# Image loads moved from SyncE's queue to ScalarE's own queue in a gated-convolution kernel

## Chip, cores and metric

The kernel runs on the 8 cores of one Trainium2 chip, each on its own share of the batch; no core talks to another. The metric is device microseconds of the slowest core. Times in the trace are counted from the first instruction of a core's program.

## What is computed

The input x has 64 images of 256 channels and 56 x 56 pixels (float32), 8 images for each core. Cut to what matters, the reference is

```python
g = group_norm(x)                    # 32 groups of 8 channels, over 8 x 56 x 56 values
y = mean(g, axis=1).reshape(64, 3136)
y = relu(y @ W1.T)                   # 196 hidden units
y = sigmoid(y @ W2.T)                # 3136 gate values for each image
y[the 1568 smallest of each image] = 0
out = x + y                          # the same gate added to all 256 channels
```

So every image is loaded, summed and squared for its group statistics, turned into 3136 mean pixels, and, for two images at a time (a pair), into gates. The median of each gate is searched for, and the masked gate is added to the image, which is stored.

## The kernel before

One core has 8 images, n = 0 to 7, in four pairs. SBUF has six slots for whole images (3.2 MB each), so images 0 to 5 have a slot from the start, and images 6 and 7 reuse the slots of 0 and 1. An image is loaded and stored in two halves of 28 rows (h = 0, 1); each half has a semaphore. Image 4's first half is written (4,0) in this document, and so on.

Every engine works through a list that is written out by hand, in order, and waits at a task until its semaphores have come:

- **SyncE (SP)** issues all transfers: two tables of constants, the four halves of images 0 and 1, W1 and W2, then the eight halves of images 2 to 5 (line 277). After that come, for each pair, the stores of its first image as parts of it are added, the loads of a later image into the slot that those stores free (`load_anew`), and the stores of its second image. In pair 0 the order is: stores of image 0 (four, of 784 KB), loads of image 6, stores of image 1, loads of image 7.
- **TensorE (PE)**: `sums` (S, line 325) sums an image's channels into row sums, and is the task that waits for a half image to be loaded (line 319); `pilot` (M0, line 340) and `means` (M) bring statistics to all channels; `var` (V, line 307 as recorded) sums the squares; `to_pixels` (X, lines 371 and 374) makes the mean pixels; `first_layer` (L1, line 399) and `second_layer` (L2, line 428) are the two matrix products of a pair; `totals` (T, line 436) counts over partitions for the search of the median; `spread` (line 459) spreads pieces of the masked gate over partitions; `keep_clock` (W, line 471) multiplies nothing of use.
- **ScalarE (ACT)**: `sum_rows` (R, line 533) reads the sums of one half image, `keep_pilot` (U0, lines 538 and 539), `keep_means` (U), `keep_sums` (C, line 554), `square` (Q, line 571, eight parts for each image from image 2 on), `variance_of` (V, line 580), `keep_pixels` (K, line 588), `relu`, `sigmoid` (Z, line 608: the gate of a pair is made), `split`, and `copy_spread` (G). It issues no transfers.
- **VectorE (DVE)** does the statistics of images 0 and 1, the search (lines 786 to 818) and most of the additions to the images (line 729); **GpSimd (POOL)** makes the coefficients of an image from its variance (`coefficients`, lines 666 to 674) and does the other additions.

Two orders matter below. On PE the part of the list around image 5 is: L1 of pair 1, M(4), S of (5,0) in two tasks with the small product `hidden_units` between them, L2 of pair 1, V(4), the first S of (5,1), M0(5), the first count T(1,0) of pair 1's search, the second S of (5,1). On ACT, around the places of the change, the list is R(3,0), Q(2,6), U0(3), Q(2,7), Q(3,0), V(2), and later R(4,0), V(3), R(4,1), U0(4), Q(4,0 and 1), K(3).

PE's M0(4) stands behind a wait for the variance V(3), as both use one PSUM bank (`take_bank`), and X(3) waits for POOL's coefficients, which wait for V(3).

Of the kernel before, what the change touches and what calls it, by code (L numbers as in the profile page):

```python
# [14 lines left out]
CUT = PIXELS // 2  # L15
EPS = 1e-5
SLOTS = 6
# [53 lines left out]
def gate_kernel(nc, x, w1, w2, table, count_table, out):  # L71
    images = x.shape[0]
    pairs = images // 2
    x_v = x.rearrange("n (p t) h w -> n p t (h w)", p=P)
    out_v = out.rearrange("n (p t) h w -> n p t (h w)", p=P)

    with ExitStack() as ctx:
        def sb(name, shape, dtype=F32):
            return ctx.enter_context(nc.sbuf_tensor(name, shape, dtype))
# [4 lines left out]
        def sem(name):  # L84
            return ctx.enter_context(nc.semaphore(name))

        xs = sb("xs", [P, SLOTS, 2, PIXELS])
# [77 lines left out]
        loaded = [[sem(f"loaded_{i}_{h}") for h in range(2)] for i in range(SLOTS)]  # L165
# [45 lines left out]
        def adds_before(pair, i):  # L211

            pooled = sum(len(on_pool[p]) for p in range(pair)) + sum(j in on_pool[pair] for j in range(i))
            return pair * ADDS + i - pooled, pooled

        def rows_until(n, h):

            return n + 1 if n < EARLY else EARLY + 2 * (n - EARLY) + h + 1

        def copy_of(pair, i):  # L220


            _, pooled = adds_before(pair, i)
            single = adds_before(pairs - 2, 0)[1] + 1
            if pooled < single:
                return gate_copy[:], False, pooled
            order, places = pooled - single, CHUNKS * QUARTERS * HIDDEN // PIECE
            place = order % places * PIECE
            weights_flat = w1_sb[:].rearrange("p c n -> p (c n)")
            return weights_flat[:, place:place + PIECE], True, max(0, pooled - places + 1) if order >= places else 0  # L230
# [4 lines left out]
        def cuts(pair, a):  # L235
            ends = store_ends[pair * 2 + a]
            return list(zip((0,) + ends[:-1], ends))

        def stores_of(pair, a, h):
            return sum(first // (PIECES // 2) == h for first, _ in cuts(pair, a))  # L240
# [3 lines left out]
        @block.sync  # L244
        def _(sp):
            def load(n, h):
                cols = slice(h * CUT, (h + 1) * CUT)
                sp.dma_start(xs[:, n % SLOTS, :, cols], x_v[n, :, :, cols]).then_inc(loaded[n % SLOTS][h], 16)  # L248

            def store(pair, a, h):  # L250
                for first, last in cuts(pair, a):
                    if first // (PIECES // 2) == h:

                        by_vector, pooled = adds_before(pair, a * PIECES + last)
                        sp.wait_ge(added, by_vector)
                        if pooled:
                            sp.wait_ge(pool_added, pooled)
                        n = pair * 2 + a
                        cols = slice(first * PIECE, last * PIECE)
                        sp.dma_start(out_v[n, :, :, cols],  # L260
                                     xs[:, n % SLOTS, :, cols]).then_inc(stored[n % SLOTS][h], 16)

            def load_anew(n, h):

                former = n - SLOTS
                sp.wait_ge(stored[n % SLOTS][h], 16 * stores_of(former // 2, former % 2, h))
                load(n, h)

            sp.dma_start(consts[:], table).then_inc(const_in, 16)
            sp.dma_start(count_consts[:], count_table).then_inc(const_in, 16)  # L270
            load(0, 0)
            load(0, 1)
            load(1, 0)
            load(1, 1)
            sp.dma_start(w1_sb[0:CHUNK], w1).then_inc(w1_in, 16)
            sp.dma_start(w2_sb[:], w2).then_inc(w2_in, 16)
            for n in range(2, SLOTS):
                load(n, 0)
                load(n, 1)
            for pair in range(pairs):  # L280
                anew = [(n, h) for n in (pair * 2 + SLOTS, pair * 2 + SLOTS + 1) if n < images for h in range(2)]
                store(pair, 0, 0)
                store(pair, 0, 1)
                for n, h in anew[:2]:
                    load_anew(n, h)
                store(pair, 1, 0)
                store(pair, 1, 1)
                for n, h in anew[2:]:
                    load_anew(n, h)

            for slot in range(SLOTS):
                for h in range(2):
                    stores = sum(stores_of(n // 2, n % 2, h) for n in range(slot, images, SLOTS))
                    sp.wait_ge(stored[slot][h], 16 * stores)
# [220 lines left out]
        def _(act):  # L515
# [2 lines left out]
            sc.preload_act_table(ACT.Sigmoid)  # L518
            last_unread = []

            def sum_rows(n, h=1):

                act.wait_ge(sums_made, 2 * n + h + 1)
                if n:

                    act.wait_ge(means_made, n)
                    act.wait_ge(*last_unread)
                last_unread[:] = rows_summed, rows_until(n, h)
                if n < EARLY:
                    sc.activation(unread.rearrange("p (b n) -> p b n", b=2), sums_ps[:, :, 0:PIECE],  # L530
                                  ACT.Copy, accum_out=row_sums[:, 0:1]).then_inc(rows_summed, 1)
                else:
                    sc.activation(unread[:, 0:PIECE], sums_ps[:, h, 0:PIECE],  # L533
                                  ACT.Copy, accum_out=row_sums[:, h:h + 1]).then_inc(rows_summed, 1)
# [96 lines left out]
            def run(tasks):  # L631
                for task, *args in tasks:
                    task(*args)

            R, U0, U, C, Q, V, K = sum_rows, keep_pilot, keep_means, keep_sums, square, variance_of, keep_pixels

            A, E, Z, D, G = parts, relu, sigmoid, split, copy_spread
            run([(R, 0, 1), (C, 0), (U, 0), (V, 0), (K, 0), (R, 1, 1), (C, 1), (U, 1), (V, 1), (K, 1), (A, 0),  # L640
                 (E, 0), (Z, 0), (D, 0, 0), (D, 0, 1), (R, 2, 0), (U0, 2), (Q, 2, 0, 3), (R, 2, 1), (C, 2), (U, 2),
                 (Q, 2, 3, 6), (R, 3, 0), (Q, 2, 6, 7), (U0, 3), (Q, 2, 7, 8), (Q, 3, 0, 1), (V, 2), (Q, 3, 1, 3),
                 (R, 3, 1), (Q, 3, 3, 4), (C, 3), (K, 2), (G, 0, 2), (U, 3), (Q, 3, 4, 6), (G, 0, 4), (Q, 3, 6, 8),
                 (R, 4, 0), (V, 3), (R, 4, 1), (U0, 4), (Q, 4, 0, 2), (K, 3), (C, 4), (Q, 4, 2, 5), (A, 1), (U, 4),
                 (Q, 4, 5, 6), (E, 1), (Q, 4, 6, 7), (R, 5, 0), (Q, 4, 7, 8), (Z, 1), (V, 4), (D, 1, 0), (U0, 5),
                 (Q, 5, 0, 1), (R, 5, 1), (D, 1, 1), (Q, 5, 1, 2), (C, 5), (K, 4), (Q, 5, 2, 3), (U, 5),
                 (Q, 5, 3, 8), (R, 6, 0), (V, 5), (U0, 6), (Q, 6, 0, 3), (K, 5), (Q, 6, 3, 4), (R, 6, 1), (C, 6),
# [8 lines left out]
        def _(pool):  # L656
# [29 lines left out]
            def add(pair, i):  # L686

                pool.wait_ge(copied, adds_before(pair, i)[1] + 1)
                a, c = divmod(i, PIECES)
                values = xs[:, (pair * 2 + a) % SLOTS, :, c * PIECE:(c + 1) * PIECE]  # L690
                copy, _, _ = copy_of(pair, i)
                gate = copy.unsqueeze(1).to_broadcast([P, 2, PIECE])
                nc.gpsimd.tensor_tensor(values, values, gate, ALU.add).then_inc(pool_added, 1)  # L693
# [155 lines left out]
```

## Time and profile before

| what | value |
| --- | --- |
| median of 3 runs | 205.28 us (205.0 to 205.28) |
| profiled execution, slowest core (core 7) | span 203.2 us |
| spans of all 8 cores | 197.3 to 203.2 us |
| busy: PE, DVE, ACT, POOL | 70%, 59%, 43%, 28% of the span |
| HBM read, written | 30.80 MB, 25.69 MB (278 GB/s over the span) |

For the profiled execution only its span is on record, 203.2 us on the slowest core; the runs' median lies 2.1 us above that. The busy shares are means over stages that differ: in the first 50 us the core waits mostly for its loads, in the last 20 us for its stores, and in between ACT, PE and DVE hand each other work in the fixed orders above. What a change in the middle costs is read from the chain of waits there, not from these shares.

### The profile page before, as it was taken

The page shows a single profiled execution, that of the slowest core. Times are in us where ns is not written, and L with a number is a line of the kernel's source. Part 1 is how long each engine was busy: PE and PEld are TensorE (multiplying, and loading weights), DVE is VectorE, ACT ScalarE, POOL GpSimd, SP SyncE. Part 2 cuts the span into 40 slices and gives each one's busy share as a digit, 9 for nine tenths or more (in the row PEclk, how much of TensorE's full clock was granted, in tenths as well). Part 3 has the DMA queues.
Part 4 walks back from the last instruction along what each step waited for, and adds up shares of the span by engine and source line. Part 5 has one row for each costly group of instructions (what it writes and reads, how often), then busy time and mean ns, then how long its engine had stood idle before and what let it go on. Part 6 is the DMA issues. An engine that isn't in the chain of part 4 may idle for free.

```text
span 203.2 us, 3356 instructions; the slowest of 8 cores (197.3 to 203.2 us)
## 1 busy us (share of the span) xinstructions
PE 141.8 (70%) x1251; PEld 62.4 (31%) x1251; DVE 119.8 (59%) x328; ACT 88.1 (43%) x225; POOL 57.0 (28%) x58
## 2 busy tenths in 40 slices
PE   0789869480889869999999899979889501127300
PEld 0223425350323316265352744235453100001000
DVE  0078854000046693894187477799788899889500
ACT  2003021010048995997899868589502620002100
POOL 0000101000030040720130203793206999009920
PEclk9979999878599995797999759999999955555555
DMA  5999999998999999996999989999703783708996
GB/s 99 316 309 327 338 220 219 222 227 180 403 303 307 338 335 324 355 404 217 258 319 396 270 214 336 409 347 345 296 0 133 294 363 163 316 0 299 364 356 248
DMA packets 12785, 56.72 MB, mean 279 GB/s; under 512 B 782, under 2 KB 2318, under 8 KB 12558
## 3 DMA queue, kind: packets, MB, share of 16 engines
q1 hardware_dynamic: 12768, 56.49, 85.1%
q8 instruction: 10, 0.16, 0.3%
q14 instruction: 7, 0.06, 0.1%
HBM read 30.80 MB, written 25.69 MB: 278 GB/s over the span
## 4 chain that ended last, share of the span: by engine, by line
PE 28%; DMA 23%; DVE 17%; ACT 15%; POOL 6%; issue 3%; SPq 2%; POOLq 1%; ACTq 0%; DVEq 0%
DMA w_sb<-w 23%; ACT marks L571 11%; PE net_bank L428 7%; PE sums_ps L325 5%; PE spread_ps L459 5%; DVE marks L786 4%; DVE small L788 4%; PE net_bank L399 4%; POOL xs L693 4%; DVE xs L729 3%; PE stat_bank L374 3%; ACT marks L533 2%; SPq L248 1%; POOL small L669 1%; DVE small L797 1%
## 5 line engine op out<-in xcount | busy, mean ns | idle before, releaser
L571 ACT ACTIVATE marks<-xs,small 128x784 uint8<-128x784 f32 x48 | 45.6, 950 | 1.3
L786 DVE TENSOR_SCALAR_CACHE_REDUCE marks<-gates,small 128x392 uint8<-128x392 f32 x40 | 24.8, 621 | 33.2 <-ACT gates L608 31.9
L729 DVE TENSOR_TENSOR xs<-xs,spread_ps 128x784 f32<-128x784 f32 x42 | 38.4, 966 | 8.2 <-PE spread_ps L459 8.0
L325 PE MATMUL sums_ps<-xs,consts 128*32 128x392 f32 x256 | 28.5, 540 | 4.8 <-DMA xs<-x 4.8
L471 PE MATMUL spread_ps<-count_consts 128*128 128x512 f16 x88 | 25.7, 425 | 4.7 <-DMA count_consts<-count_table 4.7
L693 POOL TENSOR_TENSOR xs<-xs,w_sb 128x784 f32<-128x784 f32 x14 | 25.4, 1841 | 11.4 <-ACT w_sb L629 11.4
L459 PE MATMUL spread_ps<-masks,count_consts 128*128 128x392 bf16 x64 | 21.3, 404 | 8.5 <-DVE masks L818 4.2
L740 DVE BATCH_NORM_STATS2 masks<-xs 128x6 f32<-128x392 f32 x32 | 15.4, 554 | 15.2 <-DMA xs<-x 15.2
L693 POOL TENSOR_TENSOR xs<-xs,gate_copy 128x784 f32<-128x784 f32 x8 | 14.9, 1864 | 25.5 <-ACT gate_copy L629 25.5
L428 PE MATMUL net_bank<-w_sb,hidden 98*32 98x392 f32 x128 | 14.9, 583 | 6.7 <-DMA w_sb<-w 6.7
L629 ACT COPY w_sb<-spread_ps 128x392 f32<-128x392 f32 x14 | 6.4, 490 | 28.9 <-PE spread_ps L459 28.9
L436 PE MATMUL count_bank<-count_consts,small 128*128 128x16 f16 x40 | 7.3, 183 | 14.7 <-DVE marks L786 14.5
L471 PE MATMUL net_bank<-count_consts 128*128 128x512 f16 x63 | 17.4, 387 | 0.0
L399 PE MATMUL net_bank<-w_sb,pixels 112*32 112x196 f32 x224 | 14.2, 419 | 2.7 <-DMA w_sb<-w 2.7
L669 POOL TENSOR_TENSOR small<-small,consts 128x1 f32<-128x1 f32 x8 | 5.2, 654 | 32.2 <-ACT small L577 31.7
L459 PEld LDWEIGHTS spread_ps<-masks,count_consts 128*128 128x128 bf16 x64 | 5.5, 106 | 28.0 <-DVE xs L729 17.6
L374 PE MATMUL stat_bank<-small,group_sums 128*112 128x4 f32 x112 | 14.1, 255 | 0.0
L666 POOL TENSOR_SCALAR small<-small 128x1 f32<-128x1 f32 x6 | 2.3, 385 | 40.4 <-ACT small L580 40.4
L788 DVE TENSOR_TENSOR small<-small,count_consts 128x1 int32<-128x1 int32 x40 | 13.6, 341 | 0.0
L374 PEld LDWEIGHTS stat_bank<-small,group_sums 128*112 128x112 f32 x112 | 13.6, 201 | 0.0
L471 PEld LDWEIGHTS spread_ps<-count_consts 128*128 128x128 f16 x88 | 8.1, 108 | 17.6 <-issue 8.6
L792 DVE SCALAR_TENSOR_TENSOR small<-count_bank,count_consts 128x16 int32<-128x16 f32 x40 | 6.8, 171 | 11.4 <-PE count_bank L436 11.4
(67 smaller groups left out, 144.9 us busy)
## 6 DMA issues: line engine op xcount, KB each, us to landing
xs<-x SPq DMA_DIRECT2D x16, 1568.0 KB, 28.2
out<-xs SPq DMA_DIRECT2D x18, 784.0 KB, 8.4
out<-xs SPq DMA_DIRECT2D x5, 1568.0 KB, 6.0
w_sb<-w SPq DMA_DIRECT2D x2, 2401.0 KB, 34.3
out<-xs SPq DMA_DIRECT2D x5, 392.0 KB, 3.5
out<-xs SPq DMA_DIRECT2D x1, 1176.0 KB, 6.5
consts<-table SPq DMA_DIRECT2D x1, 99.5 KB, 1.9
count_consts<-count_table SPq DMA_DIRECT2D x1, 89.5 KB, 3.5
```

The costliest lines, as they stand in the source:

```text
L325: last = t.matmul(sums_ps[32 * q:32 * q + 32, b, 0:PIECE], channel_to_rows, xs[:, n % SLOTS, t2, lo:lo + PIECE], start=t2 == 0, stop=t2 == 1)
L374: last = t.matmul(pixel_ps[:, k * QUARTERS:(k + 1) * QUARTERS], group_sums[:, k * CHUNK:(k + 1) * CHUNK], coef, start=False, stop=k == CHU ...
L399: last = t.matmul(parts_ps[32 * q:32 * q + 32, :], pixels[:, 2 * c:2 * c + 32], w1_sb[0:CHUNK, c, :], start=k == 0, stop=k == CHUNKS - 1)
L428: last = t.matmul(net_ps[32 * q:32 * q + 32, :], hidden[:, u, window:window + 2 * ROWS], w2_sb[:, u, lo:lo + PIECE], start=c == 0, stop=c ...
L459: t.matmul(spread_ps[j % SPREADS][:, 0:PIECE], wide(terms[:, 2 * c + a:2 * c + a + 1], P), upper(masks[:, pair % 2, :]), start=True, stop= ...
L471: t.matmul(unread_bank[:, :], before, before.unsqueeze(1).to_broadcast([P, 4, P]), start=True, stop=True)
L571: sc.activation(unread, xs[:, n % SLOTS, t2, lo:lo + CUT // 2], ACT.Square, bias=minus_shift[n % 2], accum_out=squares[n % 2][:, j:j + 1]) ...
L693: nc.gpsimd.tensor_tensor(values, values, gate, ALU.add).then_inc(pool_added, 1)
L729: v.tensor_tensor(values, values, gate, ALU.add).then_inc(added, 1)
L740: return v.bn_stats(stats[:, j * 6:j * 6 + 6], xs[:, n % SLOTS, t2, lo:lo + PIECE])
L786: v.tensor_scalar(ties, gate, value, None, ALU.is_lt, ALU.add, accum_out=below).then_inc(counted, 1)
L788: v.tensor_tensor(kept[:, ROWS:ROWS + 1], candidate, turn[:, k + 1:k + 2], ALU.bitwise_xor)
```

## The change

SP issues the loads of images 2 and 3 only. The loads of images 4 and 5 are issued by ACT, on its own queue: `load(4)` (two transfers of 1568 KB, no wait ahead of either) right behind R(3,0), and `load(5)` right behind R(4,0). Everything else keeps its place.

```diff
-            for n in range(2, SLOTS):
+            for n in range(2, 4):
                 load(n, 0)
                 load(n, 1)
...
+            def load(n):
+
+                for h in range(2):
+                    cols = slice(h * CUT, (h + 1) * CUT)
+                    act.dma_start(xs[:, n % SLOTS, :, cols], x_v[n, :, :, cols]).then_inc(loaded[n % SLOTS][h], 16)
+
...
-            A, E, Z, D, G = parts, relu, sigmoid, split, copy_spread
+            A, E, Z, D, G, I = parts, relu, sigmoid, split, copy_spread, load
...
-                 (Q, 2, 3, 6), (R, 3, 0), (Q, 2, 6, 7), (U0, 3), (Q, 2, 7, 8), (Q, 3, 0, 1), (V, 2), (Q, 3, 1, 3),
+                 (Q, 2, 3, 6), (R, 3, 0), (I, 4), (Q, 2, 6, 7), (U0, 3), (Q, 2, 7, 8), (Q, 3, 0, 1), (V, 2), (Q, 3, 1, 3),
...
-                 (R, 4, 0), (V, 3), (R, 4, 1), (U0, 4), (Q, 4, 0, 2), (K, 3), (C, 4), (Q, 4, 2, 5), (A, 1), (U, 4),
+                 (R, 4, 0), (I, 5), (V, 3), (R, 4, 1), (U0, 4), (Q, 4, 0, 2), (K, 3), (C, 4), (Q, 4, 2, 5), (A, 1), (U, 4),
```

## Rows read from the trace of the kernel before

**Rows 1.** The page's head: span of the slowest core.

```profile
span 203.2 us, 3356 instructions; the slowest of 8 cores (197.3 to 203.2 us)
```

**Rows 2.** The chain that ended last: start us, us, engine, tile, line.

```profile
70.29 1.04 ACT marks L571 x2
...
76.39 0.38 PE stat_bank L371 x2
...
88.24 0.34 PE stat_bank L371 x2
...
112.63 0.17 ACT small L580 x2
...
116.95 2.77 PE sums_ps L325 x16
119.84 3.27 PE net_bank L399 x56
```

**Rows 3.** Line 248 on SP, the issues of (4,0) and (5,1): ns, start; us to landing.

```profile
L248 SPq DMA_DIRECT2D xs<-x x1: 22116/22116/22116, 23.9 to 23.9; - x1
DMA to landing us min/median/max: 51.4/51.4/51.4
...
L248 SPq DMA_DIRECT2D xs<-x x1: 6432/6432/6432, 56.0 to 56.0; - x1
DMA to landing us min/median/max: 33.8/33.8/33.8
```

**Rows 4.** SP's timeline, 80 to 125 us: stores of image 0, loads of image 6.

```profile
82.07 5.44 SPq L260 DMA_DIRECT2D out<-xs  x4
94.80 3.96 SPq L248 DMA_DIRECT2D xs<-x  x2
```

**Rows 5.** Line 248 on SP, the issue of (6,0): ns, start; us to landing.

```profile
L248 SPq DMA_DIRECT2D xs<-x x1: 599/599/599, 94.8 to 94.8; - x1
DMA to landing us min/median/max: 9.2/9.2/9.2
```

**Rows 6.** ACT's timeline, 86 to 88 us: R(4,0), V(3), R(4,1).

```profile
86.08 0.50 ACT L533 ACTIVATE marks<-sums_ps 128x392 uint8<-128x392 f32 x1
...
86.57 0.17 ACT L580 ACTIVATE small<-stat_bank 128x8 f32<-128x8 f32 x1
...
87.24 0.50 ACT L533 ACTIVATE marks<-sums_ps 128x392 uint8<-128x392 f32 x1 [0.41 <-PE sums_ps L325]
```

**Rows 7.** PE's timeline: S of (4,0), of (4,1), of (5,0), of (5,1).

```profile
80.97 1.53 PE L325 MATMUL sums_ps<-xs,consts 128*32 128x392 f32 x8
...
85.16 0.87 PE L325 MATMUL sums_ps<-xs,consts 128*32 128x392 f32 x8
...
95.08 0.85 PE L325 MATMUL sums_ps<-xs,consts 128*32 128x392 f32 x7
...
99.73 0.84 PE L325 MATMUL sums_ps<-xs,consts 128*32 128x392 f32 x7
```

**Rows 8.** Busy by stretch: us, five engines, granted PE clock, DMA share, GB/s.

```profile
87.00:93.00 6.00, 6.00 (x62) 3.64 (x62) 6.00 (x8) 5.65 (x14) 0.98 (x3) 0.81 0.99 390
...
99.00:105.00 6.00, 5.89 (x71) 3.20 (x64) 3.76 (x15) 5.25 (x16) 2.87 (x5) 1.00 0.95 322
```

**Rows 9.** The same view, stretches of low and of full clock.

```profile
115.00:121.00 6.00, 6.00 (x45) 3.34 (x48) 3.29 (x14) 4.25 (x11) 0.00 (x0) 0.50 0.89 193
138.00:140.00 2.00, 2.00 (x20) 1.76 (x20) 1.93 (x7) 1.97 (x5) 1.66 (x1) 1.00 1.02 353
149.00:152.00 3.00, 2.56 (x58) 1.73 (x57) 2.90 (x7) 0.32 (x1) 0.00 (x0) 1.00 0.00 0
```

**Rows 10.** PE's timeline: X(5) at low clock; X(6), L1 at full clock.

```profile
114.38 2.54 PE L374 MATMUL stat_bank<-small,group_sums 128*112 128x4 f32 x14
...
138.04 1.52 PE L374 MATMUL stat_bank<-small,group_sums 128*112 128x4 f32 x14
...
149.03 2.53 PE L399 MATMUL net_bank<-w_sb,pixels 112*32 112x196 f32 x56
```

## The prediction

> **What bounds the kernel now.** I began with the page's head: the slowest core needs 203.2 us [rows 1]. No time is recorded for the profiled execution beyond this span; the runs' median, 205.28 us, lies 2.1 us above it, and I add what the change costs in the span to the median. No engine is busy all the time, so I read the chain of waits next [rows 2]. Around the places where ACT would issue loads it runs over ACT itself: at 70.29 us ACT squares image 2 directly behind R(3,0), the variance follows, POOL's coefficients, and at 76.39 X(2) on PE, behind which all of PE's list waits. At 88.24 the chain goes through X(3), which is released in the same way by V(3). From about 101 to 112.63 it is again ACT, with the squares of image 5, whose start needs M0(5) on PE, and M0(5) stands behind the first S of (5,1).
>
> Then the loads. On SP the issue of (4,0) began at 23.9 and that of (5,1) at 56.0; each waited long for room in the queue (22.1 and 6.4 us) and its data landed 51.4 and 33.8 us after, so (4,0) at 75.3 and (5,1) at 89.8 [rows 3]. PE begins the S of (4,0) at 80.97, of (4,1) at 85.16, of (5,0) at 95.08, of (5,1) at 99.73 [rows 7]: the loads of images 4 and 5 are some 5.7 to 10 us early and no engine waits for them. SP's next work, the stores of image 0, comes at 82.07 [rows 4], long after its last issue ended (62.5). So SP's blocked issues cost nothing, and there is nothing to win there.
>
> **The change, part by part.** *Removed from SP:* four issues. They hid in SP's idle time, so this is worth 0. *Added on ACT:* four issues and no wait. The nearest price is SP's own unblocked issue, 0.60 us [rows 5]; two make 1.2 us for a load. The ends: 0.6 us for a load if ACT's queue works on the issues while R (0.49 us from its start to V(3)'s [rows 6]) still runs, and 1.5 us if ACT needs a little more than SP. I take 1.2, because ACT's rows show one operation beginning only when the one before is nearly through.
>
> *Load 4, behind R(3,0).* Behind it in ACT's list stand the squares of image 2 and V(2), and for these wait POOL and X(2). ACT has no idle time there, so X(2) comes 1.2 us later and with it the rest of PE's list: +1.2. The data: issued at about 70.3, when the SP queue has nearly run dry. The load of (6,0), on an almost empty queue, landed 9.2 us after its issue [rows 5], so (4,0) lands at 79.5 and (4,1), 1.6 MB at 322 GB/s [rows 8] or 5.0 us behind it, at 84.5. Needed at 80.97 + 1.2 = 82.2 and 85.16 + 1.2 = 86.4 [rows 7]: in time by 2 us. The cover of 5.7 us has become thin, but costs 0.
>
> *Load 5, behind R(4,0).* R(4,0) stood at 86.08, V(3) directly behind at 86.57 [rows 6]; now at 87.3, then 1.2 us of issue, then V(3). X(3) waits for V(3) through POOL, so PE is late by 1.2 + 1.2 = 2.4 us from 88.24 on [rows 2]. R(4,1) had waited 0.41 us for PE [rows 6], which takes a little off ACT's own delay but nothing off V(3)'s. L1 and L2 of pair 1 follow on PE without a gap, so S of (5,0) would begin at 95.08 + 2.4 = 97.5 and S of (5,1) at 102.1.
>
> The data of image 5 now starts at 87.8 (86.08 + 0.5 + 1.2), where before it had almost landed, and it is not alone: the stores of image 0 (from 82.07 on [rows 4], now about 83.3, the last at about 88) no longer queue behind it, they run beside it. Alone, (5,0) lands at 87.8 + 9.2 = 97.0, of which 5.0 are transfer and 4.2 the way there and back, and (5,1) 5.0 later at 102.0: then both are just in time. That is the lower end. With the last two stores (1.6 MB) beside (5,0), 3.2 MB at the 390 GB/s of the mixed stretch [rows 8] take 8.2 us: (5,0) lands at 87.8 + 4.2 + 8.2 = 100.2, 2.7 late, and (5,1) at 105.2. The upper end: once the stores have landed, SP issues (6,0), earlier than the 94.80 of before [rows 4]; if it takes half of the engines from (5,1), that needs 10 us instead of 5.0 and lands at 110.2. I take 105.2, between the ends: the stores are issued at the same time for certain, while (6,0) stands behind them on SP's queue.
>
> Rows 4 and 8 show loads and stores behind each other on one queue only. The Trainium skill, "DMA: Bandwidth & Descriptors", section "Queues, rings and completion order", says that each DMA engine takes turns between the queues that it has work for, a packet at a time. A load's rows of 6272 bytes against a store's of 3136 would then give the load two thirds of 390 GB/s: by an estimate from it (5,0) lands at 98.2 and (5,1) at 104.4, and the sum would be 210.0 instead of 210.8.
>
> *The sum.* S of (5,1) begins at 105.2 instead of 99.73: +5.5 us, in which the 2.4 us of issue are contained. M0(5), T(1,0) and behind them the whole search of pair 1 and the squares of image 5 are behind this S, so all engines are late by this. Is it given back? After 101 the chain goes from engine to engine to the end without a wait for a load, and SP's loads of images 6 and 7 come earlier rather than later, but nothing on the path waited for them. So no: 205.28 + 5.5 = **210.8 us** (span about 208.7). Its own range is 208.5 to 215.8 (from (5,1) at 103 to 110.2).
>
> **The rivals.** *Only the issues cost.* If the loads of image 5 get most of the engines at once, they land in time, and 2 x 1.2 us remain: 207.7; with issues partly hidden 2 x 0.6: 206.5. For it speaks that "alone" (5,1) is just in time (102.0 against 102.1); against it, that the stores are there for certain.
>
> *No change.* ACT's queue hides the issues behind running work and the loads come in time, or, so that the change doesn't do what it says, ACT's issues reach the DMA engines so early that the loads are as early as before: 205.3. Against it: each load stands behind an R that waits for data of image 3 or for sums of image 4.
>
> *Faster, by PE's clock.* From 115 to 121 PE was granted 0.50 of its clock, the lower level of 1.2 GHz, after pauses in which it waited on ACT and POOL; it had 1.00 in 99 to 105 [rows 8, 9]. In that low stretch X(5) took 2.54 us against 1.52 for X(6) at 1.00, and L1 3.27 against 2.53, S of image 6 2.77 against two times 0.87 [rows 2, 7, 9, 10]: 1.0 + 0.7 + 1.1 = 2.8 us, all on the chain. If the shifted pauses keep the clock up there and the change costs less than 2.8 before it, the kernel is faster: with the hidden issues 205.28 + 1.2 - 2.8 = 203.7. It decides at a delay of 2.8 us; above that the low clock can only soften the loss. Nothing in the trace says why the pauses should become fewer: the change adds pauses.
>
> *Worse.* (5,1) shares with (6,0) and the pause of several us on PE brings another stretch at 0.50 behind it, by which X, S and L1 lost 2.8 us above: 215.8 + 2 to 3, about 218.
>
> **How the numbers follow.** A measurement of this kernel tells a difference of about 0.2% (0.4 us). Late image 5, as forecast: 0.60. Only the issues: 0.22. No change: 0.07. Faster by the clock: 0.05. Worse: 0.06. The range of 206.5 to 215.8 takes in the first two and leaves out 0.18. Faster 0.05, same 0.07, slower 0.88 (0.60 + 0.22 + 0.06).
>
> **What would show it.** In the profile of the changed kernel: ACT idle by about 1.2 us behind R(3,0) and R(4,0); X(2) at 77.6 and X(3) at 90.6; a new row of PE waiting for the loads of xs in S (line 325) between 97 and 106, some 3 us in all beyond the issues; the loads' time to landing 9 to 17 us on ACT's queue; M0(5) some 5.5 us later; from there to the end the same distances as before. Wrong it would be if line 325 waits for no load after 90 us (then the issues alone, or nothing, remain), if ACT's gaps are much over 1.2 us, or if the distance from M0(5) to the end has changed by more than 1 us.

## The result and the profile after

The changed kernel takes **220.34 us** (median of 4 runs, 218.81 to 221.69) against 205.14 us (204.76 to 205.28) for the kernel before on the same chip: a ratio of 1.073, with a 95% interval of 1.066 to 1.080. It is slower by 15.2 us. The forecast was 210.8 us with a range of 206.5 to 215.8. In some executions one die has a lower granted clock and the time is longer; ratios and intervals leave these out, medians and ranges take in all.

The page of the profiled execution (221.39 us; its slowest core is core 1) has these lines:

```profile
span 219.6 us, 3356 instructions; the slowest of 8 cores (209.8 to 219.6 us)
...
PEclk9999979666599997859955896999599995555555
DMA  5999999999982298999999997378800578344996
...
q1 hardware_dynamic: 11680, 50.07, 69.9%
q10 hardware_dynamic: 1088, 6.42, 8.2%
```

A slice is 5.5 us. SP's queue is q1, the new one q10. In the row DMA, two slices at about 66 to 77 us show a 2: in the middle of the kernel, where the transfer engines had been full, they now had almost nothing to do. Over the eight cores their share from 66 to 72 us was 0.14 to 0.39, before 0.98 to 1.00. The windows of core 1 show this stretch and the later ones; the columns are those of [rows 8]:

```profile
66.00:71.00 5.00, 4.62 (x56) 1.69 (x52) 3.51 (x17) 4.76 (x12) 0.00 (x0) 1.00 0.30 121
71.00:76.00 5.00, 3.53 (x33) 1.30 (x25) 3.17 (x17) 4.08 (x12) 0.00 (x0) 1.00 0.12 31
...
105.00:111.00 6.00, 0.88 (x20) 0.42 (x12) 0.71 (x3) 1.52 (x6) 1.93 (x4) 0.81 0.99 301
111.00:117.00 6.00, 5.48 (x37) 2.90 (x38) 1.05 (x5) 2.83 (x8) 0.38 (x1) 0.50 0.99 383
117.00:123.00 6.00, 6.00 (x39) 3.07 (x38) 2.99 (x15) 3.35 (x9) 0.55 (x1) 0.55 1.04 347
```

From 66 to 76 us the DMA share is 0.30 and 0.12. From 105 to 111 it is full again, and now PE is the one with nothing to do (busy 0.88 of 6 us). After that PE works, but at 0.50 and 0.55 of its clock, the lower level of 1.2 GHz for most of it.

PE's timeline says what it waited for (core 1, then the same line on core 7, the core that was slowest before):

```profile
101.09 0.87 PE L325 MATMUL sums_ps<-xs,consts 128*32 128x392 f32 x8 [1.62 <-DMA xs<-x]
...
105.66 0.23 PE L307 MATMUL stat_bank<-small,consts 128*32 128x8 f32 x8
111.52 1.53 PE L325 MATMUL sums_ps<-xs,consts 128*32 128x392 f32 x8 [5.64 <-DMA xs<-x]
```

```profile
98.40 1.53 PE L325 MATMUL sums_ps<-xs,consts 128*32 128x392 f32 x8 [6.30 <-DMA xs<-x]
...
101.95 3.97 PE L428 MATMUL net_bank<-w_sb,hidden 98*32 98x392 f32 x32
...
109.37 1.54 PE L325 MATMUL sums_ps<-xs,consts 128*32 128x392 f32 x8 [3.41 <-DMA xs<-x]
```

These are S of (5,0) and of (5,1), the answers to the last two lines of [rows 7]. On core 7, (5,0) moved from 95.08 to 98.40 and (5,1) from 99.73 to 109.37; both wait for their load, and S takes 1.53 us instead of 0.85 at the lower clock. Over the eight cores the mean start of S went from 92.3 to 98.7 us for (5,0) and from 97.3 to 109.0 us for (5,1).

ACT's timeline on core 1 shows the issues, and the chain of waits what came of them:

```profile
72.71 0.50 ACT L539 ACTIVATE marks<-sums_ps 128x392 uint8<-128x392 f32 x1
72.75 0.63 ACTq L525 DMA_DIRECT2D xs<-x  x1
...
73.41 0.61 ACTq L525 DMA_DIRECT2D xs<-x  x1
74.07 0.95 ACT L577 ACTIVATE marks<-xs,small 128x784 uint8<-128x784 f32 x1 [0.77 <-ACT marks L539]
...
87.96 0.55 ACTq L525 DMA_DIRECT2D xs<-x  x1
...
88.54 0.68 ACTq L525 DMA_DIRECT2D xs<-x  x1
...
89.26 0.18 ACT L586 ACTIVATE small<-stat_bank 128x8 f32<-128x8 f32 x1 [0.75 <-issue]
...
113.85 0.17 ACT L544 ACTIVATE small<-stat_bank 128x1 f32<-128x1 f32 x1 [6.78 <-PE stat_bank L307]
```

```profile
87.92 0.50 ACT marks L539
88.54 22.94 DMA xs<-x
111.52 1.53 PE sums_ps L325 x8
```

The issue begins 0.04 us after R, works beside it, and ACT is idle for only 0.77 and 0.75 us ahead of its next operation (0.77 to 0.79 us on the eight cores, and 0.75 to 1.45 us on the seven where nothing else held it up). The chain then goes from the second issue of image 5 through 22.94 us of transfer to S of (5,1): this one load is 10.4% of the span. ACT's line 544, the answer to U0, waits 6.78 us behind it.

**Where the 15 us arose.** I read, for each core of the profiled execution, when ACT begins a few fixed operations, and took the mean over the eight cores. Differences to the kernel before, in us:

| kernel | gate of pair 0 | U0(3) | V(3) | gate of pair 1 | U0(5) | V(5) | gate of pair 2 | end |
| --- | --- | --- | --- | --- | --- | --- | --- | --- |
| before, at | 56.1 | 70.3 | 85.2 | 97.3 | 98.8 | 110.0 | 125.8 | 200.8 |
| after | +0.5 | +1.2 | +1.0 | +8.3 | +12.1 | +14.8 | +13.8 | +14.9 |
| e1d | +1.4 | +2.3 | +2.4 | +3.5 | +3.5 | +4.2 | +3.3 | +2.9 |
| e2 | +1.0 | +1.9 | +8.3 | +8.9 | +8.9 | +9.1 | +8.4 | +8.7 |
| e4 | +0.8 | +0.7 | +0.7 | +2.6 | +3.3 | +9.8 | +8.6 | +11.7 |
| e5 | +0.2 | +0.9 | +0.5 | +10.2 | +10.1 | +10.1 | +9.4 | +9.1 |
| e6 | +1.6 | +2.4 | +2.0 | +2.0 | +2.6 | +4.9 | +4.1 | +7.9 |
| e7 | +0.2 | +1.3 | +1.1 | +8.7 | +12.3 | +12.5 | +12.2 | +12.9 |
| e8 | +0.9 | +3.5 | +3.4 | +3.2 | +3.2 | +4.0 | +3.2 | +3.5 |
| e9 | +0.1 | +3.6 | +3.2 | +3.3 | +3.3 | +3.5 | +3.0 | +3.5 |
| e11 | -0.4 | -0.4 | -0.1 | -0.2 | -0.2 | +2.7 | +2.4 | +3.2 |
| e12 | +1.2 | +1.2 | +1.3 | +1.3 | +1.3 | +1.8 | +1.6 | +2.7 |

e3 has no row, as its profiled execution was the longest of its four; e1c is the kernel of e1d. The gate of pair 0 is made before any effect of the change, so what stands in its column, -0.4 to +1.6 us, is scatter between executions; differences of that size in one profile prove nothing, and a row is best read against its own first column. In the changed kernel the loss comes in three places: by the gate of pair 1 (the wait for (5,0), and L2 at low clock), by U0(5) (the wait for (5,1)), and by V(5) (the low clock behind the pause). Nothing of it is given back.

### The profile page after: what moved, and what is told of

It is laid out like the page before. It is cut to its first block, busy times and chain, and to the rows that moved or that the text cites. A ratio compares the mean times of both kernels' runs of the same rounds, so it can differ in the third digit from the quotient of the medians.

```text
span 219.6 us, 3356 instructions; the slowest of 8 cores (209.8 to 219.6 us)
## 1 busy us (share of the span) xinstructions
PE 151.9 (69%) x1251; PEld 65.3 (30%) x1251; DVE 119.2 (54%) x328; ACT 88.8 (40%) x225; POOL 56.3 (26%) x58
## 4 chain that ended last, share of the span: by engine, by line
DMA 32%; PE 27%; DVE 16%; ACT 10%; POOL 5%; issue 2%; SPq 2%; POOLq 1%; ACTq 0%; DVEq 0%
DMA w_sb<-w 22%; DMA xs<-x 10%; ACT marks L577 8%; PE net_bank L428 5%; PE net_bank L471 5%; DVE marks L792 4%; PE sums_ps L325 4%; PE spread_ps L459 4%; PE stat_bank L374 3%; DVE small L794 3%; POOL xs L699 3%; DVE xs L735 3%; PE net_bank L399 2%; SPq L248 1%; ACT marks L539 1%
## 5 line engine op out<-in xcount | busy, mean ns | idle before, releaser
L325 PE MATMUL sums_ps<-xs,consts 128*32 128x392 f32 x256 | 30.7, 578 | 14.2 <-DMA xs<-x 14.2
L471 PE MATMUL spread_ps<-count_consts 128*128 128x512 f16 x88 | 26.5, 436 | 4.4 <-DMA count_consts<-count_table 4.4
L699 POOL TENSOR_TENSOR xs<-xs,w_sb 128x784 f32<-128x784 f32 x14 | 25.5, 1844 | 11.4 <-ACT w_sb L635 11.4
L746 DVE BATCH_NORM_STATS2 masks<-xs 128x6 f32<-128x392 f32 x32 | 15.4, 554 | 16.6 <-DMA xs<-x 16.6
L471 PE MATMUL net_bank<-count_consts 128*128 128x512 f16 x63 | 21.7, 466 | 0.0
L699 POOL TENSOR_TENSOR xs<-xs,gate_copy 128x784 f32<-128x784 f32 x8 | 14.9, 1862 | 22.7 <-ACT gate_copy L635 22.7
L428 PE MATMUL net_bank<-w_sb,hidden 98*32 98x392 f32 x128 | 15.2, 590 | 5.6 <-DMA w_sb<-w 5.6
L399 PE MATMUL net_bank<-w_sb,pixels 112*32 112x196 f32 x224 | 15.6, 448 | 2.1 <-DMA w_sb<-w 2.1
L374 PEld LDWEIGHTS stat_bank<-small,group_sums 128*112 128x112 f32 x112 | 14.2, 207 | 0.0
L325 PEld LDWEIGHTS sums_ps<-xs,consts 128*32 128x32 f32 x256 | 6.3, 117 | 22.5 <-DMA xs<-x 16.3
## 6 DMA issues: line engine op xcount, KB each, us to landing
xs<-x ACTq DMA_DIRECT2D x4, 1568.0 KB, 12.3
```

Of the source, the lines that this page charges most:

```text
L325: last = t.matmul(sums_ps[32 * q:32 * q + 32, b, 0:PIECE], channel_to_rows, xs[:, n % SLOTS, t2, lo:lo + PIECE], start=t2 == 0, stop=t2 == 1)
L374: last = t.matmul(pixel_ps[:, k * QUARTERS:(k + 1) * QUARTERS], group_sums[:, k * CHUNK:(k + 1) * CHUNK], coef, start=False, stop=k == CHU ...
L399: last = t.matmul(parts_ps[32 * q:32 * q + 32, :], pixels[:, 2 * c:2 * c + 32], w1_sb[0:CHUNK, c, :], start=k == 0, stop=k == CHUNKS - 1)
L428: last = t.matmul(net_ps[32 * q:32 * q + 32, :], hidden[:, u, window:window + 2 * ROWS], w2_sb[:, u, lo:lo + PIECE], start=c == 0, stop=c ...
L471: t.matmul(unread_bank[:, :], before, before.unsqueeze(1).to_broadcast([P, 4, P]), start=True, stop=True)
L746: return v.bn_stats(stats[:, j * 6:j * 6 + 6], xs[:, n % SLOTS, t2, lo:lo + PIECE])
```

## The experiments

The kernels fall in three groups: which load costs (e2, e3, e6), which mechanism (e1, e4, e5, e7), and whether there is a place for the issues that costs nothing (e8, e9, e11, e12).

**e2: only image 4 on ACT's queue.** Image 5 stays on SP, as before.

```diff
-            for n in range(2, 4):
+            for n in (2, 3, 5):
...
-                 (R, 4, 0), (I, 5), (V, 3), (R, 4, 1), ...
+                 (R, 4, 0), (V, 3), (R, 4, 1), ...
```

> Only the load of image 4 is on ScalarE, behind R(3,0); SyncE loads image 5 behind image 3. Theory: one issue gap, and (4,0) and (4,1) landing around 80 and 85, barely in time or up to 1 us late: +1 to +3 us (206 to 208.5). Image 5 then lands about when it did before or later by sharing with image 4, still before PE needs it. Rival (the early move of image 4 starts the loss): more than half of the 15 us, 213 and up.

214.59 us, ratio 1.039 (1.029 to 1.049), far more than expected. All of it is there by V(3) (+8.3). SP's queue now carries image 5 ahead of its need while image 4 is moved beside it: on core 1, (5,0) lands at 80.0 and (5,1) at 90.0, but (4,0) only at 87.2 and (4,1) at 93.8, and PE waits 5.3 us for the first. So this kernel does not isolate load 4 of the change; it shows that two queues share the engines, and that the load which is needed first pays if another runs beside it.

**e3: only image 5 on ACT's queue.**

```diff
-            for n in range(2, 4):
+            for n in range(2, 5):
...
-                 ..., (R, 3, 0), (I, 4), (Q, 2, 6, 7), ...
+                 ..., (R, 3, 0), (Q, 2, 6, 7), ...
```

> Only the load of image 5 is on ScalarE, behind R(4,0); SyncE loads image 4 behind image 3. Theory: nearly the whole loss, as (5,0) and (5,1) land 10 to 20 us after their issue, beside the stores of image 0 and the loads of image 6: PE waits in S (line 325) for 6 us or more, 214 to 219. Rival (image 4): under 209.

223.05 us, from 219.46 to 224.53; there is no interval, as only the fastest of its four executions enters a comparison. It lies 13.7 us above the median of before in this comparison (205.75). As far as one execution tells, the issue of image 5 behind R(4,0) is enough for nearly the whole loss, and giving image 4 back to SP gains nothing.

**e6: load 5 one step earlier**, behind R(3,1) instead of R(4,0).

```diff
-                 (R, 4, 0), (I, 5), (V, 3), ...
+                 (R, 4, 0), (V, 3), ...
...
-                 ..., (R, 3, 1), (Q, 3, 3, 4), ...
+                 ..., (R, 3, 1), (I, 5), (Q, 3, 3, 4), ...
```

> Both loads on ScalarE's queue, but load(5) is issued behind R(3,1), some 12 us earlier than behind R(4,0). Theory (the time at which load 5 is issued is what costs): image 5 lands before 95 and PE waits for no load there; what is left are two gaps of issues, the second beside an idle time of ScalarE: 205.5 to 207.5. Rival (a queue of ScalarE's own costs, whenever it is used, by sharing or by the issues): 212 and up.

212.95 us, ratio 1.034 (1.026 to 1.043): 7 us are saved, but not the 13 to 15 expected. Image 5 hardly costs now (U0(5) +2.6, of which 1.6 stood there already at the gate of pair 0), yet the loss comes later: +4.9 at V(5), +7.9 at the end. Between 74 and 150 us PE waits for loads of xs on core 0 three times, 6.4 us in all, now for images 6 and 7, whose loads landed on the eight cores at 108.0 to 113.9 ((6,0)) and 135.0 to 139.1 us ((7,1)), against 100.8 to 104.0 and 127.5 to 130.4 before. My theory, that only the landing of image 5 matters, fell with this. By its number the rival fits, a cost of the second queue whenever it is used; e4, which has none, and e8 speak against it. Another theory took its place: the idle transfer engines at 66 to 76 us are time that all later transfers lack, and moving load 5 only decides which image waits for it.

**e4: the same times, without ACT and without a second queue.** SP issues the loads of images 4 and 5 as late as ACT did, by waiting for the same row sums.

```diff
-            for n in range(2, SLOTS):
+            for n in range(2, 4):
                 load(n, 0)
                 load(n, 1)
+            for n in (4, 5):
+                sp.wait_ge(rows_summed, rows_until(n - 1, 0))
+                load(n, 0)
+                load(n, 1)
```

> No load is on ScalarE: SyncE loads image 4 after a wait for R(3,0) and image 5 after a wait for R(4,0), so the times of issue are those of the changed kernel, but all transfers stay on one queue, the stores of image 0 behind load 5 and load 6 behind those. Theory A (the late issue alone costs: the queue runs dry near 70 us and image 5 lands when it lands, 97 and 102): +4 to +7 us, 209 to 212. Theory B (what costs is that two queues share the engines): under 208. Theory C (late issue, with nothing due to sharing): as slow as the changed kernel, 217 and up.

217.34 us, ratio 1.057 (1.049 to 1.066). No engine but SP issues anything, no queue shares with another, and most of the loss is there all the same. It falls elsewhere: (5,0) lands at 89.8 to 98.7 and (5,1) at 96.2 to 103.4 us, earlier than in the changed kernel, since the stores now queue behind them (gate of pair 1 only +2.6). So images 6 and 7 come late instead: on core 7, between 74 and 150 us, PE waited for loads seven times,

```profile
PE sums_ps L329 <- DMA xs<-x: 12.2, 7, 6.6
```

12.2 us in all, the longest 6.6 us, for image 6. By its number this is theory C, by its path it is not, as S of (5,1) is only 3.3 us later than before (mean). That the issues moved to another engine is not needed for most of the loss; that they moved to a later time is enough.

**e5: no sharing with load 6.** The changed kernel, in which SP holds the loads of image 6 back until (5,1) has landed.

```diff
                 former = n - SLOTS
+                if n == SLOTS:
+                    sp.wait_ge(loaded[SLOTS - 1][1], 16)
```

> As the changed kernel, but SyncE holds the loads of image 6 until (5,1) has landed. Theory B (load 6 takes half of the engines from (5,1)): (5,1) lands some 3 to 5 us earlier, near 105, and the time falls by 2 to 4 us, to 216 to 218. Rival (the engines have no spare time anyway, so image 6 then is what comes late): 219 to 223.

214.0 us, ratio 1.045 (1.036 to 1.054): 6 us less than the changed kernel, more than the 2 to 4 expected. (5,1) lands at 103.0 to 106.4 us (mean 104.9), in the changed kernel at 105.6 to 111.5 (mean 108.9). PE's timeline and the windows of core 1:

```profile
98.97 1.54 PE L327 MATMUL sums_ps<-xs,consts 128*32 128x392 f32 x8 [6.61 <-DMA xs<-x]
...
102.52 4.85 PE L430 MATMUL net_bank<-w_sb,hidden 98*32 98x392 f32 x32
...
107.26 0.83 PE L327 MATMUL sums_ps<-xs,consts 128*32 128x392 f32 x8
```

```profile
98.00:104.00 6.00, 5.03 (x32) 1.89 (x36) 0.00 (x0) 2.28 (x6) 0.00 (x0) 0.50 0.66 189
104.00:108.00 4.00, 4.00 (x44) 1.10 (x36) 0.00 (x0) 1.02 (x6) 0.00 (x0) 0.67 0.40 94
108.00:112.00 4.00, 3.85 (x44) 2.57 (x41) 3.22 (x13) 3.63 (x11) 2.50 (x5) 1.00 1.03 403
```

There is one pause left, for (5,0), and L2 runs at 0.50 behind it (4.85 us against 2.82 on core 7 before). S of (5,1) follows without a wait, at full speed, and from there on nothing is lost (U0(5) +10.1, end +9.1). So sharing with load 6 made (5,1) 4.0 us later (mean), and cost some 6 us with what followed.

**e7: PE kept busy in the pauses.** The changed kernel, with matmuls of no use (8 ahead of S of (5,0), 16 ahead of S of (5,1)) into a bank that is free there.

```diff
+            def fill(times):
+
+                for _ in range(times):
+                    t.matmul(count_bank[:, :], before, before.unsqueeze(1).to_broadcast([P, 4, P]),
+                             start=True, stop=True)
...
-                 ... (S, 5, 0, 1), (H, 1) ... (V, 4), (S, 5, 2, 3) ...
+                 ... (F, 8), (S, 5, 0, 1), (H, 1) ... (V, 4), (F, 16), (S, 5, 2, 3) ...
```

> As the changed kernel, with 8 more matmuls of no use on PE ahead of the first S of (5,0) and 16 ahead of the first S of (5,1), so that PE works through most of the time in which it waited for these loads; the loads themselves are untouched. Theory (a pause of 5 to 7 us is followed by a stretch at 0.50 of the clock, which costs 2 to 4 us between M0(5) and V(5)): the clock stays near 1.00 behind the wait and the time falls by 2 to 4 us, to 216 to 218. Rival (the distance M0(5) to V(5) grew for another reason, ScalarE's order or late sums): no change, or slower by the fillers, 220 to 223.

217.8 us, ratio 1.053 (1.045 to 1.062), below the interval of the changed kernel and as expected. The windows of core 1:

```profile
108.00:114.00 6.00, 6.00 (x54) 3.26 (x53) 1.64 (x11) 2.15 (x7) 1.60 (x3) 1.00 0.99 330
114.00:120.00 6.00, 5.75 (x55) 2.08 (x54) 4.57 (x20) 5.88 (x14) 0.93 (x1) 1.00 1.02 392
```

The granted clock is 1.00 where the changed kernel had 0.56 and 0.50 in the same two windows, and the loss between U0(5) and V(5) is gone (+12.3, +12.5; in the changed kernel +12.1, +14.8). The low clock behind the pause at (5,1) is worth 2 to 2.5 us.

**e1: the issues alone.** SP loads all images as before; ACT issues, at the two places, two transfers of 2 pixels of each channel into a scratch tile that nobody reads. It was timed twice (e1c, e1d), the second time with more executions.

```diff
+            def probe(n):
+
+                for h in range(2):
+                    act.dma_start(scratch[:, 2 * (n - 4) + h], x_v[n, :, :, h * 2:h * 2 + 2]).then_inc(probed, 16)
...
-                 (R, 3, 0), (Q, 2, 6, 7), ... (R, 4, 0), (V, 3), ...
+                 (R, 3, 0), (I, 4), (Q, 2, 6, 7), ... (R, 4, 0), (I, 5), (V, 3), ...
```

> SyncE loads all images as before; ScalarE issues two transfers of 256 rows of 8 bytes into unused memory behind R(3,0) and two behind R(4,0), so only the price of issuing on ScalarE is left. Theory (the data comes late, the issues are cheap): two gaps of about 0.8 us on ScalarE, +1 to +2 us in all. Rival (the issues, by their place on the path, are a large part of the loss): +5 us or more.

> The kernel of the issues alone once more, with more rounds, as the first timing of it scattered (206.4 to 210.3). Theory: the issues cost 0.5 to 1.5 us in all, ratio 1.002 to 1.008. Rival: the 210 of most runs is real, ratio 1.015 and up.

e1c: 210.2 us (206.39 to 210.25), no interval. e1d: 211.16 us, ratio 1.015 (1.005 to 1.025). ACT's timeline on core 4:

```profile
70.84 0.77 ACTq L527 DMA_DIRECT2D scratch<-x  x1
71.65 0.95 ACT L579 ACTIVATE marks<-xs,small 128x784 uint8<-128x784 f32 x1 [0.92 <-ACT marks L541]
```

```profile
87.00 1.12 ACTq L527 DMA_DIRECT2D scratch<-x  x1
88.17 0.18 ACT L588 ACTIVATE small<-stat_bank 128x8 f32<-128x8 f32 x1 [1.20 <-issue]
```

ACT is idle for 0.92 and 1.20 us (means of the eight cores 0.97 and 1.14). Beyond its first column the kernel has lost 1.5 to 2.9 us from the gate of pair 1 on. The expected 0.5 to 1.5 was too little; the 2.4 of the prediction lies in the interval (1.1 to 5.1 us). The issues alone thus explain a fifth of the 15 us by the ratio (3.1 us), and a third at most.

**e8: all four issues behind R(3,0).**

```diff
-                 (R, 3, 0), (I, 4), (Q, 2, 6, 7), ... (R, 4, 0), (I, 5), (V, 3), ...
+                 (R, 3, 0), (I, 4), (I, 5), (Q, 2, 6, 7), ... (R, 4, 0), (V, 3), ...
```

> Both loads on ScalarE's own queue, both right behind R(3,0), so image 5 is issued some 15 us earlier than in the changed kernel and stands directly behind image 4. Theory A (the time of issue of image 5): image 5 lands near 85 and 90 to 92 as in the kernel before, ScalarE loses about 2 us once, 207 to 209. Theory B (the second queue beside SyncE's is what costs): 212 and up, as with load(5) behind R(3,1).

209.81 us, ratio 1.023 (1.015 to 1.030), a little above the 207 to 209 expected. (5,1) lands at 91.2 to 100.9 us. The loss is there by U0(3), 2.6 us beyond the gate of pair 0, and hardly grows. It is as large as ACT's idle time at the four issues in a row (2.2 to 3.7 us on the eight cores, mean 2.6). On core 1 this is dearer than the two times two of the changed kernel (0.77 + 0.75):

```profile
69.17 0.63 ACTq L525 DMA_DIRECT2D xs<-x  x1
...
69.83 2.29 ACTq L525 DMA_DIRECT2D xs<-x  x3
72.17 0.95 ACT L577 ACTIVATE marks<-xs,small 128x784 uint8<-128x784 f32 x1 [2.46 <-issue]
```

**e9: all four behind R(2,1)**, about 5 us earlier, while SP's queue still has work.

```diff
-                 ..., (R, 2, 1), (C, 2), ...
+                 ..., (R, 2, 1), (I, 4), (I, 5), (C, 2), ...
```

> Both loads on ScalarE's own queue, both behind R(2,1), some 5 us before the queue of SyncE runs dry near 68 to 71 us. Theory (the engines' time lost while no queue holds work is what all later loads pay for): the DMA share stays near 1.0 from 60 to 90 us, images 4 to 7 land about as in the kernel before, (3,0) and (3,1) up to 4 us later as they share; 205.5 to 208.5, less than with both behind R(3,0) (209.8). Rival (sharing between two queues costs by itself): 210 and up.

208.94 us, ratio 1.0125 (1.006 to 1.019). Windows of core 0 and ACT's timeline of core 1:

```profile
66.00:72.00 6.00, 3.07 (x29) 1.27 (x32) 2.16 (x11) 5.01 (x12) 0.00 (x0) 1.00 0.99 319
```

```profile
64.42 3.53 ACTq L525 DMA_DIRECT2D xs<-x  x3
67.99 0.81 ACT L560 COPY group_sums<-sums_ps 128x784 f32<-128x784 f32 x1 [3.69 <-issue]
```

With the engines at 0.99 on this core at 66 to 72 us (mean of the eight 0.91), PE waits for no load after 74 us on any core, and the distances from U0(3) to the end are those of before. What is left, +3.5 us, stands in one place: ACT's idle time at the four issues, 3.69 us on core 1 and 2.3 to 4.3 us on the eight cores (mean 3.4).

**e11 and e12: nothing but the time of the issues.** The kernel before, in which SP issues all loads, but (4,0) and all behind it wait for R(3,0) (e11) or for R(2,1) (e12).

```diff
             for n in range(2, SLOTS):
+                if n == 4:
+                    sp.wait_ge(rows_summed, rows_until(3, 0))
                 load(n, 0)
                 load(n, 1)
```

In e12 the value is `rows_until(2, 1)`.

> All loads on SyncE, those of images 4 and 5 together behind a wait for R(3,0): the times of issue of the kernel with both loads behind R(3,0) on ScalarE (209.8), without the second queue and without issues on ScalarE. Theory (the dry time of the queue, not the second queue): images 4 and 5 at 76 to 91, image 6 and 7 some 3 to 5 us late, 208 to 211. Rival (the second queue): under 206.5.

> All loads on SyncE, those of images 4 and 5 behind a wait for R(2,1), some 5 us before the queue runs dry; no second queue, no issues on ScalarE. Theory (only engine time that is lost while no queue holds work is paid for): DMA share near 1.0 from 60 to 90 us, all loads land as in the kernel before, ratio 0.997 to 1.004. Rival (the wait on the loads costs in itself, or the engines idle anyway): 1.01 and up.

e11: 210.37 us, ratio 1.018 (1.012 to 1.024). e12: 207.96 us, ratio 1.006 (1.002 to 1.010). The windows of core 0, e11 first:

```profile
66.00:72.00 6.00, 4.96 (x58) 1.86 (x52) 4.11 (x21) 5.71 (x16) 0.00 (x0) 1.00 0.15 32
72.00:78.00 6.00, 4.35 (x28) 3.13 (x28) 3.19 (x7) 3.99 (x11) 2.38 (x3) 0.76 0.99 302
```

```profile
66.00:72.00 6.00, 5.31 (x43) 1.92 (x40) 4.02 (x18) 5.73 (x16) 0.00 (x0) 1.00 0.84 297
```

In e11 the engines moved 32 GB/s for 6 us on this core (18 to 183 GB/s on the eight, before 329 to 345). No image up to 5 held PE up by more than 0.8 us for that, and the table shows nothing up to U0(5). Then (6,0) landed at 104.8 to 110.8 us, on the mean 6.2 us later than before, and PE waited for images 6 and 7, on core 0 4.04 and 1.25 us. So 5 us of empty engines at 66 us were paid for 35 us later. In e12 the engines were at 0.84 on core 0 (mean of the eight 0.79, in e11 0.25), and little is left of the loss; why it is still 0.6% and not nothing, these runs don't settle.

No version was faster than the kernel before.

## Why the prediction was wrong

The mechanism was the one forecast, a late image 5, but the sum holds other sizes. In the forecast, (5,1) was issued at 88.4 (87.8 and one issue of 0.6) and due at 99.73, 11.3 us later; it landed 16.8 us after its issue, so 5.5 us late. In the changed kernel, as means over the eight cores, it was issued at 85.0, due at 97.3 as before, 12.3 us later, and landed 23.9 us after its issue (21.2 to 25.5): S is 11.6 us late. (The mean of the cores was 2.4 us ahead of core 7 at this S, and core 7 gave me my times; that moves issue and need alike.) So the transfer's 7.1 us more is the term that was mis-sized, 1.0 us went the other way, and 3.2 us came behind S: 5.5 + 7.1 - 1.0 + 3.2 = 14.8, against 14.9 between the mean spans (200.8 and 215.7).

- *SP's issues, worth 0:* right; nothing became faster by their removal.
- *The issues on ACT, 2 x 1.2 us:* the order of size was right. ACT's gaps were 0.78 and 1.09 us in the changed kernel (means of the cores, the second without core 5, where PE ended the wait) and 0.97 and 1.14 in e1d, and e1d's whole cost fits the 2.4. By V(3) the changed kernel had lost only 0.5 us beyond its first column, less than 2.4.
- *Load 4 just in time:* right on the whole. On core 1 its halves landed at 81.0 and 84.9 us, and PE waited there for no load between 74 and 100 us; on four other cores it waited for (4,1), 0.3 to 0.7 us on three and 2.78 us on core 5.
- *(5,0), 12.4 us from issue to landing:* nearly right; 14.2 us as a mean (12.7 to 15.7), so 1.8 of the 7.1 us.
- *(5,1), 5.0 us behind (5,0), "between the ends":* here failed the step that decided the likeliest case; it was 10.3 us, the other 5.3 of the 7.1. I had worked out just this as the upper end, 10 us with load 6 sharing the engines, and set it aside since "(6,0) stands behind them on SP's queue". But SP issued (6,0) as soon as the first stores had freed the slot; on core 1 (SP's timeline, against [rows 4]):

```profile
83.89 5.12 SPq L260 DMA_DIRECT2D out<-xs  x4
94.58 10.91 SPq L248 DMA_DIRECT2D xs<-x  x2
```

On the eight cores this issue began at 85.6 to 94.6 us, everywhere before even (5,0) had landed. e5 shows it from the other side: with load 6 held back, (5,1) lands 5.8 us behind (5,0) (mean) instead of 10.3, and 20.1 us after its issue instead of 23.9. So load 6, which the sum put at nothing, took 3.8 of the 7.1 us. On the eight cores PE waited 5.0 to 9.7 us for the two halves, where the forecast had some 3.

The other 3.3 us stand in e5 too, and there only stores run beside load 5. In e4, where load 5 is on SP's queue and the stores stand behind it, (5,1) took 13.3 us, close to the forecast for "alone" (102.0 - 88.4 = 13.6). So, as far as e4 and e5 can be compared, the stores cost 6.8 us, where the sum had 3.2. Between the issue of (5,0) and the landing of (5,1) 2.3 MB of stores and 1.7 MB of load 6 were moved, by the packets; the sum had 1.6 MB of stores. And all queues together moved 278 to 309 GB/s (means of the eight cores, three windows from 84 to 102 us), not the 390 that the sum took from [rows 8].

- *"The same distances to the end":* failed by 3.2 us (mean). The pause was followed by the lower clock, which I had, with the sharing, in the rival "Worse" (218 us, chance 0.06). e7 shows the clock's part, 2 to 2.5 us. That rival was the nearest case; its chance was far too low.
- *"Not given back":* right. But half of its reason was wrong: images 6 and 7 did not come earlier. (6,0) was issued 1.9 us earlier on the mean and landed 8.6 us later (110.8 against 102.2). Nobody waited for it because S of (6,0) was by then 15.4 us late itself; in e4, e6 and e11, where it is less late, PE waits for just these images.
- *Turns between queues:* counted from the trace's packets of core 1, the queues moved:

```
us            ACT's queue, GB/s    SP's queue, GB/s
72 to 74      0                    0
94 to 96      260                  118 (stores)
96 to 98      267                  118 (stores)
104 to 106    135                  118 (load 6)
```

Against the stores, whose rows are half as long, ACT's load got two thirds; against load 6, with rows as long, about half. The Trainium skill, "DMA: Bandwidth & Descriptors", section "Queues, rings and completion order", with its turns of one packet for each queue, agrees with both. The estimate drawn from it, 210.0 us, was as far off as mine, as it too left load 6 out.

What I had not seen at all lies behind the images: the transfer engines were full before the change at 66 to 78 us (in the windows 66 to 72 and 72 to 78, share 0.96 to 1.00 on the eight cores), and in these kernels a load that was issued only when the queue was empty made the later transfers late. From 60 to 84 us a core of the changed kernel moved 5.8 MB (mean), before 7.9 MB; at the 338 GB/s of 66 to 72 us before, the 2.1 MB are 6 us. That e4 loses 11 to 12 us with no second queue, and e11 loses 3.6 us (from its first column to the end) with images 4 and 5 hardly late, supports this.

The lost time is not always paid, though. e8 left the engines as empty as e11 (5.7 and 5.6 MB from 60 to 84 us), and its (6,0) also landed over 6 us later than before (108.8), but beyond the 2.6 us of its issues it lost nothing more on the mean; PE waited for images 6 and 7 on some cores only. That ACT's delay had moved the need as well is the likely reason: S of (6,0) came 4.1 us later than before. In e5 the share fell to 0.34 (mean) from 102 to 108 us, and nothing was lost behind it. How the 15 us split between the empty stretch and what ran beside load 5 was not measured by itself.

## What to carry to other kernels

An issue that is early, blocked and on an idle engine costs nothing and keeps the transfer engines fed; before moving it to a later time, look whether the DMA share of that stretch is near 1, and take every later transfer as late by the idle time; the kernel pays what goes beyond their slack. When a load begins to be late, look which transfer the other queue will issue before this one has landed: it takes its share of the engines from the one that is needed. A pause of PE costs more than its length if the clock falls behind it.

## What the runs showed of the hardware

- Two issues by ACT behind a running operation left it idle for 0.75 to 1.45 us in the changed kernel and for 0.79 to 1.34 us in e1d (two places on the eight cores, one left out where PE ended the wait); four in a row for 2.2 to 3.7 us in e8 (mean 2.6) and 2.3 to 4.3 us in e9 (mean 3.4), where SP's queue still had work.
- The (5,1) half (1.6 MB, behind (5,0)) took 13.3 us from issue to landing with nothing beside it (e4), 20.1 with stores on the other queue (e5) and 23.9 with stores and then a load there (changed kernel; means of the eight cores).
- The first packets of (5,0), issued onto ACT's queue while SP's carried stores, moved 2.1 to 5.0 us after the issue on the eight cores; those of (4,0), onto engines nearly idle, after 1.4 to 2.7 us.
- After a pause of 5.64 us on core 1, with PE busy 0.88 of 6 us, PE was granted 0.50 and 0.55 over the next two windows; with matmuls of no use in the pause it had 1.00.
